# First FFN: rows sent to slot order and results scattered by token and rank, as in the second FFN

## The edit

The first FFN takes the second one's way. `slot_rows` and `results` now exist twice in DRAM, one for each FFN; `table`, `xn_rows` and `y_rows` go, and with them the table's load and transposes, the gathers per step, the result stores in slot order and the 96 gathers ahead of the attention. The first two tiles of every expert in `slot_rows[0]` (17.3 MB) are blanked at the start in 8 transfers, with the load of x for groups 1 to 3 issued after the fifth; the first send waits for all 8. `results[0]` (12.6 MB) is blanked behind them, and `slot_rows[1]` in the first expert loop, 264 KB per expert, for the last 56 experts (8 experts' share ahead of the loop). The normalised rows of a group are now written into one of the two halves of `x_sb`, so group g waits for the sends of group g - 2. The third tile of an expert with over 256 tokens is blanked only when it is used. The loops over groups of the first FFN are unrolled.

```diff
--- before
+++ after
-    table = nc.dram_tensor("table", (SLOTS, 2), F32).ap()
-    xn_rows = nc.dram_tensor("xn_rows", (N, D), F32).ap()
-    slot_rows = nc.dram_tensor("slot_rows", (SLOTS, XW), F32).ap()
-    results = nc.dram_tensor("results", (SENT, D), F32).ap()
-    y_rows = nc.dram_tensor("y_rows", (SLOTS + 1, D), F32).ap()
+    slot_rows = [nc.dram_tensor(f"slot_rows{f}", (SLOTS, XW), F32).ap() for f in range(FFNS)]
+    results = [nc.dram_tensor(f"results{f}", (SENT, D), F32).ap() for f in range(FFNS)]
...
-            sp.wait_ge(s_blank_made, 1)
-            sp.dma_start(table.rearrange("(p n) c -> p (n c)", p=P), blank).then_inc(s_blank, 16)
-            load_x(1, GROUPS, s_x)
-
-            def store_xn(g):
-
-                wait_alone(sp, s_xn, g * GT + GT)
-                sp.dma_start(xn_rows.rearrange("(t p) d -> p t d", p=P)[:, bass.ds(g * GT, GT), :],
-                             xn[:, :, :]).then_inc(s_xn_stored, 16)
+            main_rows = [rows.rearrange("(e q n) w -> q e (n w)", e=E, n=2)[0:P] for rows in slot_rows]
+
+            def blank_slots(f, e, n, s_):
+                sp.dma_start(main_rows[f][:, bass.ds(e, n), :], blank_rows(n, 2 * XW)).then_inc(s_, 16)
+
+            sp.wait_ge(s_blank_made, 2)
+            for i in range(E // FIRST_FILL):
+                blank_slots(0, i * FIRST_FILL, FIRST_FILL, s_first_blank)
+                if i == E // FIRST_FILL // 2:
+                    load_x(1, GROUPS, s_x)
...
-            def load_slots(b, e, used):
+            def load_slots(f, b, e, used):
 
                 if used is not None:
                     wait_alone(sp, s_xT_ps, used)
-                    wait_alone(sp, s_row_f, used - STEPS)
+                    wait_alone(sp, s_row_f, used)
                 sp.dma_start(x_sb[:, b * MT:(b + 1) * MT, :],
-                             slot_rows[bass.ds(e * CAP, MAIN), :].rearrange("(c p) w -> p c w", p=P)).then_inc(s_slots_in[b], 16)
-
-            def load_experts():
+                             slot_rows[f][bass.ds(e * CAP, MAIN), :].rearrange("(c p) w -> p c w", p=P)).then_inc(s_slots_in[b], 16)
+
+            def load_experts(f):
...
+                        load_slots(f, e % W_BUFS, r * ROUND_E + e, used)
+                        if f == 0:
+                            blank_slots(1, r * ROUND_E + (A_FILLS + e - ROUND_E), 1, s_blank_slots)
...
-                def store(r, t):
-                    step = r * ROUND + t
-                    wait_alone(sp, s_y, step + 1)
-                    row = r * (ROUND_E * CT * P) + (t // MT * CT + t % MT) * P
-                    sp.dma_start(y_rows[bass.ds(row, P), :], y_sb[:, t % Y_BUFS, :]).then_inc(s_stored[t % Y_BUFS], 16)
...
-            def load_table():
-                sp.wait_ge(s_sent, SENDS * GROUPS)
-                sp.dma_start(table_sb[:, :, :], table.rearrange("(h t s) c -> t h (s c)", h=2, s=P)).then_inc(s_table, 16)
-
-            back_rows = results.rearrange("(t k) c -> t k c", k=TOP_K)
+            back_rows = [rows.rearrange("(t k) c -> t k c", k=TOP_K) for rows in results]
+
+            def load_back(g):
+                for j in range(GT):
+                    if g:
+                        sp.wait_ge(s_added, (g - 1) * GT + j + 1)
+                    sp.dma_start(back[:, j, :, :], back_rows[0][g * S + j * P:g * S + (j + 1) * P]).then_inc(s_back[j], 16)
...
-            third = y_rows[0:SLOTS].rearrange("(e c p) d -> c p e d", c=CT, p=P)[MT]
-            for e in range(0, E, FILL_COLS):
-                sp.dma_start(third[:, e:e + FILL_COLS, :], blank_rows(FILL_COLS, D)).then_inc(s_blank_slots, 16)
-            with sp.Fori(0, GROUPS) as g:
-                store_xn(g)
-                for i in range(A_FILLS // GROUPS):
-                    blank_slots(g * (A_FILLS // GROUPS) + i)
...
+            def blank_results(f, i):
+                sp.dma_start(results[f].rearrange("(i p n) c -> i p (n c)", p=P, n=FILL_COLS)[i].rearrange("p (n c) -> p n c", c=D),
+                             blank_rows(FILL_COLS, D)).then_inc(s_blank_res, 16)
+
+            def expert_rows(f):
+
+                load_first(f)
+                for sent in s_rows_sent:
+                    sp.wait_ge(sent, (f + 1) * (SENDS * GROUPS // 2))
+                sp.wait_ge(s_xnT_ps, (f + 1) * GROUPS)
+                for e in range(W_BUFS):
+                    load_slots(f, e, e, None)
+                load_experts(f)
+                sp.wait_ge(s_w_low, STEPS * (f + 1))
+                sp.wait_ge(s_xT_ps, STEPS * (f + 1))
+                sp.wait_ge(s_row_f, STEPS * (f + 1))
+                over_rounds(sp, f, over(f, s_over[f]))
+                for i in range(Y_BUFS):
+                    sp.wait_ge(s_result[i], (f + 1) * (16 * (STEPS // Y_BUFS)))
+                sp.wait_ge(s_experts_done, f + 1)
...
+            for i in range(RES_FILLS):
+                blank_results(0, i)
+            blank_slots(1, 0, A_FILLS, s_blank_slots)
...
+            load_back(0)
             for g in range(GROUPS):
-                wait_alone(sp, s_added, (g + 1) * GT)
+                if g < GROUPS - 1:
+                    load_back(g + 1)
                 for i in range(RES_FILLS // GROUPS):
-                    sp.dma_start(res[g * (RES_FILLS // GROUPS) + i], blank_rows(FILL_COLS, D)).then_inc(s_blank_res, 16)
-
-            load_first(1)
-            for sent in s_rows_sent:
-                sp.wait_ge(sent, SENDS * GROUPS // 2)
-            sp.wait_ge(s_xnT_ps, 2 * GROUPS)
-            for e in range(W_BUFS):
-                load_slots(e, e, None)
-            load_experts()
-            sp.wait_ge(s_w_low, STEPS * 2)
-            sp.wait_ge(s_xT_ps, STEPS * 2)
-            sp.wait_ge(s_row_f, STEPS)
-            over_rounds(sp, 1, over(s_over[1]))
-            for i in range(Y_BUFS):
-                sp.wait_ge(s_result[i], 16 * (STEPS // Y_BUFS))
-            sp.wait_ge(s_experts_done, 2)
+                    blank_results(1, g * (RES_FILLS // GROUPS) + i)
+
+            expert_rows(1)
...
-            def send(g, first=False):
-
-                pool.wait_ge(s_slot, g + 1)
-                if not first:
-                    wait_alone(pool, s_sent, g * SENDS)
-                nc.gpsimd.tensor_copy(sent_idx[:, :].rearrange("p (j k) -> p j k", k=TOP_K),
-                                      slot_idx[:, bass.ds(g * GT, GT), :]).then_inc(s_slot_taken, 1)
-                nc.gpsimd.tensor_copy(sent_entry[:, :, :, :], entry[:, bass.ds(g * GT, GT), :, :]).then_inc(s_entry, 1)
-                pool.wait_ge(s_slot_taken, g + 1)
-                wait_alone(pool, s_entry, g + 1)
-                for j in range(GT):
-                    for k in range(TOP_K):
-                        n_ = j * TOP_K + k
-                        nc.gpsimd.indirect_dma_start(
-                            out=table, out_offset=bass.IndirectOffsetOnAxis(ap=sent_idx[:, n_:n_ + 1], axis=0),
-                            in_=sent_entry[:, j, k, :], in_offset=None, bounds_check=SLOTS - 1,
-                            oob_is_err=False).then_inc(s_sent, 16)
-
-            def send_rows(g):
-
-
-                wait_alone(pool, s_slot, GROUPS + g + 1)
-                wait_alone(pool, s_meta, g + 1)
-                wait_alone(pool, s_xn, (GROUPS + g + 1) * GT)
+            def send_rows(f, g):
+
+
+                n = f * GROUPS + g
+                wait_alone(pool, s_slot, n + 1)
+                wait_alone(pool, s_meta, n + 1)
+                wait_alone(pool, s_xn, (n + 1) * GT)
                 for j in range(GT):
                     for k in range(TOP_K):
                         nc.gpsimd.indirect_dma_start(
-                            out=slot_rows, out_offset=bass.IndirectOffsetOnAxis(ap=slot_idx[:, g * GT + j, k:k + 1], axis=0),
+                            out=slot_rows[f], out_offset=bass.IndirectOffsetOnAxis(ap=slot_idx[:, g * GT + j, k:k + 1], axis=0),
                             in_=x_sb[:, g % 2 * GT + j, :], in_offset=None, bounds_check=SLOTS - 1,
                             oob_is_err=False).then_inc(s_rows_sent[g % 2], 16)
...
-            def gather(o, s, at, b, c):
-                if at["reused"](X_BUFS):
-                    wait_alone(pool, o["xT_ps"], at["base"] + (s + 1 - X_BUFS))
-                i = gather_idx[:, column(s):column(s) + 1] if at["tile"] is None else idx[:, column(at["tile"]):column(at["tile"]) + 1]
-                gather_rows(x_sb[:, s % X_BUFS, 0:D], i, s_gathered[s % X_BUFS])
-
             def scatter(o, s, at, b, c):
-                wait_alone(pool, s_row_idx, at["base"] - STEPS + (s + 1))
+                wait_alone(pool, s_row_idx, at["base"] + (s + 1))
                 wait_alone(pool, o["y"], at["base"] + (s + 1))
-                scatter_rows(y_sb[:, s % Y_BUFS, :], scatter_idx[:, s:s + 1], s_result[s % Y_BUFS])
-
-            def indices_there(r, s):
-
-                if type(r) is not int and s % (ROUND // 2) == 0:
-                    wait_alone(pool, s_windows, r * 2 + (s // (ROUND // 2) - 1))
-
```

(133 more changed lines are left out.)

182 lines of the change are left out of this document (47 added, 135 removed).

## The program it belongs to

```python
        C = CAP_FACTOR * ((A + E - 1) // E)
        scores = jax.nn.softmax(x @ gate_w.T, axis=-1)
        topk_w, topk_idx = jax.lax.top_k(scores, TOP_K)
        topk_w = topk_w / (topk_w.sum(-1, keepdims=True) + 1e-20)
        flat_e = topk_idx.reshape(-1)
        flat_w = topk_w.reshape(-1)
        order = jnp.argsort(flat_e)
        se = flat_e[order]
        st = order // TOP_K
        sw = flat_w[order]
        counts = jnp.bincount(flat_e, length=E)
        offsets = jnp.cumsum(counts) - counts
        pos = jnp.arange(A) - offsets[se]
        valid = pos < C
        pos_c = jnp.minimum(pos, C - 1)
        buf = jnp.zeros((E, C, D), x.dtype).at[se, pos_c].add(jnp.where(valid[:, None], x[st], jnp.zeros((), x.dtype)))
        g = jnp.einsum('ecd,efd->ecf', buf, w_gate)
        u = jnp.einsum('ecd,efd->ecf', buf, w_up)
        eo = jnp.einsum('ecf,edf->ecd', jax.nn.silu(g) * u, w_down)
        gathered = eo[se, pos_c] * (sw * valid.astype(sw.dtype))[:, None]
        y = jnp.zeros_like(x).at[st].add(gathered).reshape(B, S, D)
        return y + _shared_swiglu(hidden_states, sh_gate, sh_up, sh_down)
...
    x = L0_attn_hidden_states
    x = x + 0.5 * _L0_ffn_ref(_layernorm(x, axis=-1), L0_ffn_gate_w, L0_ffn_w_gate, L0_ffn_w_up, L0_ffn_w_down, L0_ffn_sh_gate, L0_ffn_sh_up, L0_ffn_sh_down)
    x = x + _L0_attn_ref(_layernorm(x, axis=-1), L0_attn_w_qkv, L0_attn_b_qkv, L0_attn_w_out, L0_attn_b_out)
    x = x + 0.5 * _L0_ffn_ref(_layernorm(x, axis=-1), L0_ffn_gate_w, L0_ffn_w_gate, L0_ffn_w_up, L0_ffn_w_down, L0_ffn_sh_gate, L0_ffn_sh_up, L0_ffn_sh_down)
    return x
```

## Where the time went without the edit

| | us |
|---|---|
| median of 3 runs | 1131.83 |
| the profiled execution | 1128.71 |
| its span | 1127.0 |
| TensorE busy | 850.5 (75%) |
| VectorE busy | 791.4 (70%) |
| ScalarE busy | 611.7 (54%) |
| GpSimd busy | 610.9 (54%) |
| last matmuls of the first expert loop end | 461.2 |
| first gather of result rows is issued | 464.5 |
| last send of the second FFN's rows, from issue to landing | 2.44 |
| the load of the first slot rows behind it | 2.88 |
| first step's transposes of the second loop start | 767.5 |
| last result tile of the second FFN copied out | 1067.1 |
| first rows of `results` loaded after it | 1080.0 |

### Its profile

One profiled execution on the slowest core, in us unless ns is written; L12 is line 12 of the kernel. 1 busy time (PEld: TensorE's weight loads), 2 busy tenths in 40 slices (PEclk: granted clock), 3 DMA queues, 4 the chain that ended last, 5 costly groups with the idle time before them and its releaser, 6 DMA issues. The chain is left out here.

```text
span 1127.0 us, 24130 instructions
## 1 busy us (share of the span) xinstructions
PE 850.5 (75%) x5428; PEld 759.5 (67%) x5428; DVE 791.4 (70%) x2226; ACT 611.7 (54%) x1570; POOL 610.9 (54%) x597
## 2 busy tenths in 40 slices
PE   3677604999999999304798898777999999999400
PEld 3455403999999999303366665557999999999300
DVE  4577603888888888243486866647999999998367
ACT  3334102888888888301343524315888888887311
POOL 1666776644554453477747874772454444445133
PEclk9788855999999999756889999888999999999655
DMA  9998503888888886236633551226777777773384
GB/s 334 280 270 222 170 1 105 261 276 262 266 270 265 264 267 205 77 104 196 209 129 124 173 187 56 101 102 210 250 234 237 238 230 239 242 228 129 94 347 177
DMA packets 152278, 226.20 MB, mean 201 GB/s; under 512 B 23278, under 2 KB 108848, under 8 KB 152222
## 3 DMA queue, kind: packets, MB, share of 16 engines
q1 hardware_dynamic: 125342, 172.59, 48.6%
q0 software_dynamic: 24768, 50.89, 14.3%
q10 hardware_dynamic: 2112, 2.10, 0.5%
HBM read 135.91 MB, written 98.47 MB: 208 GB/s over the span
## 5 line engine op out<-in xcount | busy, mean ns | idle before, releaser
L755 PE MATMUL bank<-wgu_sb,xT 128*128 128x352 f32 x1560 | 318.3, 340 | 5.1 <-DVE xT L1227 3.8
L755 PEld LDWEIGHTS bank<-wgu_sb,xT 128*128 128x128 f32 x1560 | 249.1, 192 | 6.4 <-DVE wd_sb L1227 4.5
L755 PE MATMUL bank<-wd_sb,hT 88*128 88x256 f32 x1560 | 250.5, 297 | 0.0
L650 POOL DMA_INDIRECT results<-y_sb,scatter_idx x128 | 126.9, 991 | 155.3 <-ACT y_sb L1011 89.0
L755 PEld LDWEIGHTS bank<-wd_sb,hT 88*128 88x128 f32 x1560 | 202.8, 190 | 1.5 <-DVE hT L1227 0.8
L645 POOL DMA_INDIRECT x_sb<-xn_rows,gather_idx x112 | 119.1, 1063 | 117.7 <-PE bank L842 80.1
L1227 DVE TENSOR_TENSOR xT<-bank,xT 128x256 fp32r<-128x256 f32 x260 | 108.9, 419 | 55.5 <-ACT xT L1011 55.0
L1011 ACT ACTIVATE y_sb<-bank 128x256 f32<-128x256 f32 x260 | 99.9, 384 | 85.0 <-PE bank L755 84.8
L708 POOL DMA_INDIRECT shared<-y_rows,slot_idx x96 | 108.3, 1129 | 65.3 <-issue 28.7
L1011 ACT ACTIVATE xT<-bank 128x256 fp32r<-128x256 f32 x260 | 98.5, 379 | 80.0 <-PE bank L842 78.4
L1227 DVE TENSOR_TENSOR wgu_sb<-shared,wgu_sb 128x704 fp32r<-128x704 f32 x132 | 118.0, 894 | 32.2 <-ACT wgu_sb L1011 15.2
(11 more groups left out here) (172 smaller groups left out, 1264.4 us busy)
## 6 DMA issues: line engine op xcount, KB each, us to landing
shared<-w_gu SPq DMA_DIRECT2D x132, 352.0 KB
slot_rows<-blank_row SPq DMA_DIRECT2D x192, 132.0 KB
shared<-w_d SPq DMA_DIRECT2D x132, 176.0 KB
x_sb<-slot_rows SPq DMA_DIRECT2D x64, 264.0 KB, 2.9
y_rows<-y_sb SPq DMA_DIRECT2D x128, 128.0 KB
results<-blank_row SPq DMA_DIRECT2D x12, 1024.0 KB, 8.1
y_rows<-blank_row SPq DMA_DIRECT2D x8, 1024.0 KB
shared<-results SPq DMA_DIRECT2D x8, 768.0 KB
```

The source lines that it names most:

```text
L650: nc.gpsimd.indirect_dma_start(out=results, out_offset=bass.IndirectOffsetOnAxis(ap=idx_, axis=0), in_=src, in_offset=None, bounds_check=S ...
L755: return nc.tensor.matmul(out_, lhsT, rhs, start=first, stop=last)
```

## Measured

Run time went down by 2.6%.

The changed kernel takes 1102.89 us (median of 4 runs, 1100.28 to 1106.70); the kernel before took 1132.09 us beside it. The ratio is 0.974, with a 95% interval of 0.9706 to 0.9775: 29 us faster. The profiled execution has a span of 1098.5 us, before 1127.0.

The account below looks back on a forecast made before the run. Three stretches were taken to matter: the way in, set by GpSimd's sends; the first loop, on TensorE; the way out, where VectorE waits for gathered rows. 1131.8 + 14 + 2 - 32 = 1116 us, range 1101 to 1131.

Parts of the forecast that it names:

- The slower case: Blanking at 262 GB/s, sends starting near 80, loop DMA-bound by 12 us, way out gaining only 30: about 1143 us; slower 0.12.
- The 9 us: Way out of the first loop: VectorE idle time expected to stay, of 44.9 us, with 12.8 us from last tile to loaded rows.
- the 32 us: Way out of the first loop: gain from plain loads replacing 96 gathers; freed GpSimd lets it reach the second loop.
- The way into the first loop, 14 us lost: Sends wait for 17.3 MB of blanks, start near 66, end near 194; first transposes near 200 instead of 185.9.
- The first expert loop, 2 us lost: Loop stays on TensorE; blanking and 8 more columns lift DMA from 266 to about 310 GB/s: 2 us lost.

## Afterwards

### Why the prediction was right, and where its sizes were off

The prediction was 1116 us, with a range of 1101 to 1131; 1102.89 us lies near its lower end. The direction, and in which stretches time is lost and won, were right but for the first loop, where 2 us lost were forecast and none was. Three terms of the sum were mis-sized, and one was missing. The slower case that it named, blanks at 262 GB/s and a loop held by DMA, did not come (its own terms add up to 1142 us, where it said 1143).

**The main cause.** Between the first expert loop and the second FFN's loop, the kernel before fetched the result rows with 96 gathers on GpSimd. They go, and this stretch falls from 306.3 to 267.8 us. With these gathers put back alone, all else as changed, the kernel took 1143.6 us instead of 1102.9, and the stretch 309.7 us. They cost time in two ways at once: VectorE waited for the rows, and GpSimd could not send the second FFN's rows meanwhile.

**Which way they cost it.** I said that VectorE's 44.9 us of waiting for gathered rows would shrink to about 9, with a few us turned into waits for TensorE, and that GpSimd, freed, would let the gain reach the second loop: 32 us. The wait did shrink, to 6.8 us, by 38.1 us, about the 38.5 of the stretch; on balance nothing of it turned into other waits, as all idle time of VectorE in the stretch fell from 130.0 to 92.4 us. The 9 us rested on a misread row. I took the copy of the second FFN's last result tile as starting at 1067.1 us; that is the second of four, and the timeline and the chain of the kernel before have

```profile
1069.31 0.38 ACT L1011 ACTIVATE y_sb<-bank 128x256 f32<-128x256 f32 x1 [0.57 <-PE bank L755]
...
1074.19 5.79 DMA shared<-results
```

so from the last tile to the first loaded rows it is 10.3 us and not 12.8; less the same 3.8 that I took off, 6.5 us of idle time, beside the measured 6.8.

But the wait is only one of two ways in which the gathers cost time, and that it shrank by as much as the stretch does not make it the cause. With 96 gathers on GpSimd at the pace of before that nobody read, VectorE had its rows in time, and the kernel still took 1132.2 us. So of the 41 us between 1143.6 and 1102.9 us, dropping VectorE's wait alone brought 11 and freeing GpSimd the other 29 (8 and 32 by the ratios to the kernel before beside each, as these runs were on two chips). The unread gathers held GpSimd for longer than the real ones: its gathers and sends were busy 225.1 us against 216.1, with 3.5 us more between them that were no waits for VectorE. Were all of these 12.5 us the test's own, GpSimd's share would be 17 us and not 29; this is an estimate. VectorE's wait with a free GpSimd was not tested.

In the kernel before the two engines left each other little to spare: GpSimd gathered from 464.5 to 613.7 us and sent from 614.0 to 762.8 us, and in all that time it waited twice for VectorE, for a buffer to gather into and for the third group's rows (its waits in window 465 to 765 us):

```profile
POOL slot_rows L639 <- DVE x_sb L1269: 12.2, 1, 12.2
POOL shared L708 <- DVE x_res L1512: 12.2, 1, 12.2
```

Plain loads by SyncE end both costs at once. So both parts of the mechanism that I gave were at work, but I took the 32 us from VectorE's wait alone and treated the freed GpSimd as a mere condition; that the size still came near is in part luck. With gathers for the last two groups alone the kernel took 1104.0 us: 48 of them fit into the time that both engines have to spare.

**The way into the first loop, 14 us lost: measured 7.8.** The mechanism holds. The sends now wait for 17.3 MB of blank rows, and when the blanking was doubled and put ahead of them, their start moved by 45.4 us and the first transposes by 43.8. I took the blanks at 333 GB/s, the rate at which mixed traffic had moved; the trace shows 355 and 377, and the first send came at 59.3 and not at 66 us (33.6 before). From there to the first transposes it took 134.4 us, about as forecast (134).

**The first expert loop, 2 us lost: measured 0.5 won.** It was right that TensorE holds it: TensorE is busy for 200.00 of 200 us in it. The traffic rose to 302 GB/s with the DMA engines busy 0.96, and the loop took 274.8 us against 275.3. With the second FFN's slot blanks taken out of it, it took 274.8 us again.

**The third tiles, missing from the sum: 3.4 us lost.** Of these, 0.2 us lie in the second loop itself. An expert with more than 256 tokens now has its third tile's slots blanked at the moment of use, and in the second FFN four such tiles are done (132 loads of expert weights, 2 * 64 + 4). The chain of waits of the changed kernel shows what was added ahead of their load:

```profile
1014.34 0.94 POOL slot_rows L575
...
1015.62 0.82 POOL slot_rows L575
...
1016.91 0.98 POOL slot_rows L575
...
1018.19 3.10 DMA slot_rows<-blank_row,over_slot
...
1025.99 2.00 DMA x_sb<-slot_rows
```

The blank lands at 1021.3 and only then the slots' loads are issued. The diff had this; I read it and priced nothing for it.

In sum I was 6.2 us too high on the way in, 2.5 on the loop, 6.5 between the loops and 0.8 at the end, and 3.4 us too low on the third tiles: -16 - 12.6 = -28.6, the difference of the two spans.

### What to carry to other kernels

A wait of one engine for another's transfers shows one cost of them; ask also what the issuing engine can't do meanwhile, and whether that is due at the same point. Here the list of waits gives 44.9 us to VectorE; with the gathers put back it was 47.2, and removing that wait alone gave 11. To tell the two apart, leave the transfers and take away their reader, and keep their pace: without the pace, GpSimd was held until 656 us instead of 614 and the kernel took 1153.7 us, which said little. Even with it, compare how long the issuing engine is held.

A fixed order of rows and a fixed place for results (blank first, scatter once, load plainly) pays where the blanks ride in a stretch that another engine holds (blanking in the loop cost nothing), and is lost one to one where the first send waits for them (a first send 45.4 us later made the kernel 43.6 us slower).

### What the runs showed of the hardware

An indirect DMA on GpSimd, normally issued in 0.97 to 1.0 us, can stand still until a row of VectorE's multiply-adds on two SBUF operands has ended. From the kernel with 96 paced gathers (timeline, GpSimd and VectorE):

```profile
595.49 1.11 POOL L607 DMA_INDIRECT y_sb<-results,back_idx  x1 [0.30 <-issue]
596.28 9.59 DVE L1362 SCALAR_TENSOR_TENSOR x_res<-shared,w_tok,x_res 128x256 f32<-128x256 f32 x24
596.90 9.85 POOL L607 DMA_INDIRECT idle_rows<-results,back_idx  x1 [0.30 <-issue]
...
607.06 1.01 POOL L607 DMA_INDIRECT y_sb<-results,back_idx  x1 [0.30 <-issue]
```

VectorE's 24 operations end at 605.87 and the gather at 606.75, 0.88 us later. From 596 to 606 us the DMA engines were busy 0.07 at 25 GB/s, so it was not they that held it. The same kernel has gathers of 6.43 and 7.62 us, which end 0.88 us behind VectorE's other two unbroken sums (501.43 and 542.35, 9.58 and 9.59 us long); there two gathers, and one, are still issued in 1.04 to 1.27 us each after the sum has begun, ahead of the one that is held. The kernel before has it in its sends, and so has the changed one, where one send still passes ahead of the one that is held:

```profile
623.82 9.59 DVE L1512 SCALAR_TENSOR_TENSOR x_res<-shared,w_tok,x_res 128x256 f32<-128x256 f32 x24
624.41 9.85 POOL L639 DMA_INDIRECT slot_rows<-x_sb,slot_idx  x1 [0.30 <-issue]
```

```profile
592.79 9.58 DVE L1340 SCALAR_TENSOR_TENSOR x_res<-shared,w_tok,x_res 128x256 f32<-128x256 f32 x24
594.03 1.28 POOL L550 DMA_INDIRECT slot_rows<-x_sb,slot_idx  x1 [0.30 <-issue]
595.61 7.61 POOL L550 DMA_INDIRECT slot_rows<-x_sb,slot_idx  x1 [0.30 <-issue]
```

By the Trainium skill, page "SBUF — State Buffer", section "SBUF: two separate sides", VectorE and GpSimd share one pair of SBUF ports as an exclusive lock, and a GpSimd that is locked out can't write the descriptors of its DMA. It names VectorE operations in a two-port mode, and those with two SBUF inputs only against a GpSimd operation that reads SBUF, and has the lock held for one whole instruction. The traces agree that GpSimd is blocked and not slowed in proportion, with 9.85 us for one gather where its neighbours take 1.0; but the hold lasted over up to 24 instructions of about 0.4 us each, and that is what counts here. That the port is the cause was not tested by a run of its own. What it is worth here: in the kernel with paced gathers the three stalls are 6.43 + 7.62 + 9.85 - 3 * 1.0, about 21 us of GpSimd's time in a stretch that GpSimd held.
